# Six token scatters of a batch dealt out over the next batch, with three smaller moves

## The chip, the cores and the metric

The kernel runs on one core of a Trainium2 chip. A core has five engines with an instruction queue each: TensorE (PE in the profile) for matrix products and transposes, VectorE (DVE), ScalarE (ACT), GpSimd (POOL), and SyncE (SP), which only starts DMA transfers. An engine works its queue in order. It waits for others on semaphores. The metric is the device time of one run in microseconds, and the median of several runs is compared. Fewer is better.

## The reference

The input `x` has 8 batches of 256 tokens with 128 features. Three residual steps follow each other:

- `x = x + attention(layernorm(x))`: causal attention with 16 heads of 64, an RMS norm inside, and a sigmoid gate on each head.
- `x = x + retention(layernorm(x), ctx)`: 16 heads of 8 with a decay mask. The kernel computes it as sums over a running state: outer products of keys and values are summed over the positions by triangular matrices, and each token's query reads the sum.
- `x = x + experts(layernorm(x))`: 12 experts with a hidden layer of 512 and a GELU. A token goes to its 3 best experts, with softmax weights over these three.

Everything is computed in float32. Where the kernel uses the faster fp32r products, each factor is split into a high and a low part and three products are summed.

## The kernel before

**Batches in steps.** A batch's attention runs in 8 steps, one for each pair of heads (`PAIRS`). Each engine has its own `step` function with the same step numbers, so that TensorE, VectorE and ScalarE work on neighbouring pairs at the same time: at step s there are the scores of pair s, the queries and keys of pair s+1, the turning of pair s-1 (`turn`) and the weighing of pair s-2 (`weigh`). The work of three batches is interleaved: `cur` has its attention, `prev` its output projection and retention, `older` the end of its routing. Batches 1 to 6 as `cur` are six passes of a loop (`Fori(0, B - 2)`), and batch 0 and batch 7 are written out.

**A step's main ring.** TensorE writes the scores of two heads into banks of `sc` (`scores`); VectorE takes the row maxima (`maxima`, tile `nmx`); ScalarE takes the exponentials (`probs`); TensorE transposes them into `tb` (`turn`) together with `rg`, the reciprocal of the row sum times the gate, which VectorE computes in `ratio`; ScalarE evicts them (`pT_out`); TensorE weighs the values (`weigh`); VectorE scales the outcome into `oT` (`scale_out`, `v_norm`). The head 1 of all pairs uses the same bank, so the scores of pair s+1 wait for ScalarE's exponentials of pair s.

**Retention of `prev`.** In step 2 TensorE projects the attention's output (`project`), in step 3 VectorE forms the first residual and centres it (`first_residual`, tile `xn2`). GpSimd rotates it into queries (`queries`, tile `qt`). In steps 4 and 5 TensorE forms four state products (`state`), VectorE multiplies each by the queries (`read_state`, tile `prod`), and GpSimd sums the product over 8 elements in three additions (`retained`). `deviation` is a reciprocal square root in 13 small VectorE instructions that depend on each other; the second one (`brs`) belongs to `prev` and stands at the end of step 4, the third (`brs3`) in step 7. `second_residual` in step 6 needs all four sums and `brs`.

**Routing and scatters.** In step 7 and the two steps after it the best three experts and the slots of each token are found (`route_a`, `choose`, `route_b`, `route_c`). GpSimd packs the rows (`pack`) and sends them by six indirect DMAs into the table `tokens_by_expert` in device memory (`dispatch`), two halves of the batch times three experts. Lines 527 to 536 pace them by waits on the next batch's steps. After them GpSimd's queue comes to `queries` of the next batch.

**The next batch's x.** `x_T` transposes the next batch's normalised x into a half of bank `zb` in step 3, behind `weigh`. ScalarE evicts it (`xT_out`), and the next queries and keys (`qk_of`) may overwrite the bank only after that.

**The experts.** 35 tiles of 256 slots are computed, the first 7 (`EARLY`) before the last batches' tokens are needed. SyncE loads for each tile the up weights, the down weights and the tokens (`load`) into six buffers (`DEPTH`), all counted by one semaphore `ld_e`. From tile 6 on a load waits until the results of the tile six earlier are ready (`f_y`). TensorE turns the tokens, multiplies up and down; VectorE makes the low parts (`tokens`), copies the result rows (`row_i`) and forms the results (`results`), scaled by the weight that stands in the token's row in `xg`. GpSimd scatters them in two DMAs per tile. The first tiles are interleaved with the last batch's retention and routing. VectorE also plans which tile is which expert's (`early_plan` in steps 2 to 4 of batch 7, `late_plan`). For batch 7 GpSimd forms keys and two products into `wkv_sb` (line 540) between the sums of batch 6.

Of the kernel before, what the change touches and what calls it, by code (L numbers as in the profile page):

```python
# [11 lines left out]
ALU = mybir.AluOpType  # L12
# [3 lines left out]
P = 128  # L16
# [62 lines left out]
def decoder(nc, x, ctx, norm_w, wq, wkv, wout, wg, f_wg, f_wup, f_bup, f_wdown, f_bdown, tables, out):  # L79
    with ExitStack() as stack:  # L80
# [128 lines left out]
        row_i = sb("row_i", [P, DEPTH, HALVES], I32)  # L209
        bdn_sb = sb("bdn_sb", [P, E, D])  # L210
# [50 lines left out]
        ld_e = [sem(f"ld_e{u}") for u in range(DEPTH)]  # L261
        scattered = [sem(f"scattered{u}") for u in range(DEPTH)]
# [17 lines left out]
        pe_CNT, v_hit, v_filled, v_slot, v_pad, v_first, v_plan, v_fin = (sem(n) for n in ("pe_CNT", "v_hit", "v_filled", "v_slot", "v_pad", "v_first", "v_plan", "v_fin"))  # L280
        f_T, f_hi, f_w, f_xg, f_up, f_gelu, f_dn, f_y, f_out = (
# [38 lines left out]
        def _(sp):  # L320
# [20 lines left out]
            def load(n, table, k):  # L341
                u = n % DEPTH
                if n >= DEPTH:

                    sp.wait_ge(f_y, n - DEPTH + 1)
# [3 lines left out]
                sp.dma_start(wdn_sb[:, u, :, :], dn_v[bass.ds(e, 1)].rearrange("a p c d -> p (a c) d")).then_inc(ld_e[u], 16)  # L349
# [6 lines left out]
                sp.dma_start(xg[:, u, :, :], xs[bass.ds(r, SLOTS), :].rearrange("(a p) w -> p a w", p=P)).then_inc(ld_e[u], 16)  # L356

# [34 lines left out]
        def _(pool):  # L392
# [104 lines left out]
            def dispatch(b, pace=None):  # L497
# [4 lines left out]
                carry(1)  # L502
                for n in range(T * TOPK):
                    if pace is not None and n:
                        pace(n)
                        carry(3 + n)
                    t, k = divmod(n, TOPK)
                    pool.indirect_dma_start(  # L508
                        out=xs, out_offset=bass.IndirectOffsetOnAxis(ap=slot_i[:, t, k:k + 1], axis=0),
                        in_=packed[:, t, k, :], in_offset=None).then_inc(dispatched, 16)  # L510
# [6 lines left out]

            outer(0)
            with pool.Fori(0, B - 2) as i:
                queries((i, 0))  # L520
                for t in range(T):
                    retained((i, 0), t)
                keep((i, 0))
                pack((i, 0))
                outer((i, 1))

                def pace(n):
                    cur = (i, 2)
                    if n in (1, 4):
                        pool.wait_ge(v_nm, at(cur, PAIRS, 3 + n // 4))  # L530
                    if n in (2, 5):
                        pool.wait_ge(a_P, at(cur, PAIRS, 3 + n // 4))
                    if n == 3:
                        pool.wait_ge(v_norm, at(cur, PAIRS, 1))
# [11 lines left out]
            def pace_last(n):  # L546
                if n == 2:
                    queries(B - 1)
                    retained(B - 1, 0)
                if n == 5:  # L550
                    keep(B - 1)

            dispatch(B - 2, pace_last)
            pack(B - 1)
            dispatch(B - 1)

            for n in range(TILES):
# [4 lines left out]
                for a in range(HALVES):  # L562
# [3 lines left out]
                        bounds_check=TOPK * N - 1, oob_is_err=False).then_inc(scattered[u], 16)  # L566

# [914 lines left out]
```

## Time and profile before

| | us |
|---|---|
| median of 3 runs | 538.7 (538.11 to 540.05) |
| the profiled execution | 536.87 |
| its span | 535.1 |
| TensorE busy | 473.6 (89%) |
| VectorE busy | 397.5 (74%) |
| ScalarE busy | 340.0 (64%) |
| GpSimd busy | 280.4 (52%) |
| a pass of the loop | 44.3 |

The span is the time from the first to the last instruction of the profiled execution. Busy time is an average over stages that have different limits: the loop over the batches lies between 66 and 331 us, the last batch with the first tiles up to about 432 us, then come tiles at 3.43 us each. The mean granted clock of TensorE is 0.977 of full speed. The page's chain of waits follows the work that ended last back to its start: 45% of the span are TensorE, 25% VectorE, 11% GpSimd, 11% time in which nothing is waited for.

### The profile page before, as it was taken

The page shows a single profiled execution, that of the slowest core. Times are in us where ns is not written, and L with a number is a line of the kernel's source. Part 1 is how long each engine was busy: PE and PEld are TensorE (multiplying, and loading weights), DVE is VectorE, ACT ScalarE, POOL GpSimd, SP SyncE. Part 2 cuts the span into 40 slices and gives each one's busy share as a digit, 9 for nine tenths or more (in the row PEclk, how much of TensorE's full clock was granted, in tenths as well). Part 3 has the DMA queues.
Part 4 walks back from the last instruction along what each step waited for, and adds up shares of the span by engine and source line. Part 5 has one row for each costly group of instructions (what it writes and reads, how often), then busy time and mean ns, then how long its engine had stood idle before and what let it go on. Part 6 is the DMA issues. An engine that isn't in the chain of part 4 may idle for free.

```text
span 535.1 us, 12676 instructions
## 1 busy us (share of the span) xinstructions
PE 473.6 (89%) x3683; PEld 390.5 (73%) x3683; DVE 397.5 (74%) x1324; ACT 340.0 (64%) x1012; POOL 280.4 (52%) x432
## 2 busy tenths in 40 slices
PE   2879999998999999899899999858896899999990
PEld 1657786885887677678587677636675899999990
DVE  4675577887988887888798888877798465555557
ACT  3568866865875776586587577526445567777760
POOL 3400024386187258437628726852464886666664
PEclk9999999999999999999999999978997999999997
DMA  8300000000000001000000000007554787777776
GB/s 271 96 2 1 1 1 2 2 30 10 0 15 25 0 6 34 0 0 30 10 0 15 25 0 11 30 2 205 160 167 105 223 251 225 215 221 219 217 217 164
DMA packets 58196, 42.87 MB, mean 80 GB/s; under 512 B 5059, under 2 KB 51447, under 8 KB 58160
## 3 DMA queue, kind: packets, MB, share of 16 engines
q1 hardware_dynamic: 53904, 35.42, 23.6%
q0 software_dynamic: 3824, 6.49, 3.7%
q10 hardware_dynamic: 432, 0.53, 0.4%
q8 instruction: 16, 0.26, 0.2%
q14 instruction: 20, 0.16, 0.1%
HBM read 31.70 MB, written 12.16 MB: 82 GB/s over the span
## 4 chain that ended last, share of the span: by engine, by line
PE 45%; DVE 25%; POOL 11%; issue 11%; ACT 5%; DMA 1%; DVEq 1%; POOLq 0%; ACTq 0%
PE zb L740 5%; PE ob L994 5%; PE sc L779 5%; POOL tokens_by_expert L508 5%; PE ob L808 4%; PE zb L994 4%; PE sc L740 3%; PE tb_a L740 3%; PE xb L882 3%; DVE nmx L1106 3%; DVE prod L1169 2%; PE xb L857 2%; PE tb_b L740 2%; POOL spare_p L486 2%; ACT p_sb L606 2%
## 5 line engine op out<-in xcount | busy, mean ns | idle before, releaser
L597 ACT ACTIVATE qk<-zb 128x512 f32<-128x512 f32 x64 | 38.2, 598 | 76.8 <-PE zb L740 76.8
L563 POOL DMA_INDIRECT results_by_token<-y_sb,row_i x70 | 70.1, 1002 | 25.0 <-issue 24.4
L486 POOL TENSOR_TENSOR spare_p<-tri 128x1 f32<-128x1 f32 x94 | 25.7, 273 | 102.5 <-DVE xn L1187 66.9
L604 ACT ACTIVATE p_sb<-sc,nmx 128x128 f32<-128x128 f32 x128 | 47.0, 367 | 31.2 <-DVE nmx L1106 30.6
L779 PE MATMUL sc<-qk 64*128 64x256 f32 (+1 forms) x512 | 61.3, 359 | 0.2 <-ACT qk L597 0.2
L606 ACT ACTIVATE p_sb<-sc,nmx 128x256 f32<-128x256 f32 x128 | 61.0, 476 | 0.0
L508 POOL DMA_INDIRECT tokens_by_expert<-packed,slot_i x48 | 53.4, 1113 | 8.5 <-issue 7.4
L808 PE MATMUL ob<-pT,v_sb 128*64 128x256 f32 (+1 forms) x512 | 57.0, 344 | 0.9 <-DVE oT L1124 0.9
L779 PEld LDWEIGHTS sc<-qk 64*128 64x128 f32 x512 | 45.5, 192 | 15.8 <-issue 10.0
L808 PEld LDWEIGHTS ob<-pT,v_sb 128*64 128x64 f32 x512 | 31.6, 138 | 20.0 <-issue 9.1
L1106 DVE TENSOR_REDUCE nmx<-sc 128x2 f32<-128x512 f32 x64 | 43.5, 679 | 0.0
L1124 DVE TENSOR_TENSOR oT<-ob,pT 128x256 f32<-128x256 f32 x64 | 26.8, 419 | 22.0 <-PE ob L808 22.0
L472 POOL TENSOR_TENSOR sum<-prod 128x256 f32<-128x256 f32 x30 | 21.9, 729 | 39.7 <-DVE prod L1169 39.7
L1119 DVE TENSOR_TENSOR rg<-rr,gate 128x256 f32<-128x256 f32 x64 | 39.3, 615 | 2.2
L613 ACT ACTIVATE pT<-tb_b 128x512 f32<-128x512 f32 x64 | 39.8, 622 | 0.0
L613 ACT ACTIVATE pT<-tb_a 128x512 f32<-128x512 f32 x64 | 39.2, 612 | 0.4 <-PE tb_b L797 0.4
L740 PE MATMUL zb<-xT_hi,wqk_hi 128*128 128x256 f32 x112 | 37.2, 332 | 1.9 <-ACT xN_hi L585 1.9
L693 ACT ACTIVATE hT<-sc,bup_sb 128x256 f32<-128x256 f32 x72 | 28.4, 474 | 11.7 <-PE sc L740 11.7
L994 PE MATMUL zb<-wdn_sb,hT 128*128 128x128 f32 x288 | 35.4, 276 | 0.1
L1169 DVE TENSOR_TENSOR prod<-xb,qt 128x512 f32<-128x512 f32 x30 | 20.7, 688 | 19.4 <-PE xb L882 10.7
L994 PEld LDWEIGHTS zb<-wdn_sb,hT 128*128 128x128 f32 x288 | 34.0, 193 | 0.3 <-ACT hT L693 0.3
L439 POOL TENSOR_TENSOR kq<-xn,tab 128x256 f32<-128x256 f32 x8 | 5.9, 744 | 54.0 <-DVE xn L1140 53.8
(272 smaller groups left out, 1456.4 us busy)
## 6 DMA issues: line engine op xcount, KB each, us to landing
wup_sb<-in_L_ffn_Wup SPq DMA_DIRECT2D x35, 256.0 KB, 3.0
wdn_sb<-in_L_ffn_Wdown SPq DMA_DIRECT2D x35, 256.0 KB, 3.4
xg<-tokens_by_expert SPq DMA_DIRECT2D x35, 130.0 KB, 3.5
tokens_by_expert<-padding SPq DMA_DIRECT2D x12, 260.0 KB, 3.7
results_by_token<-y_sb,row_i POOLq DMA_INDIRECT x70
wkv_sb<-in_L_attn_Wkv SPq DMA_DIRECT2D x2, 512.0 KB, 6.2
ctx_b<-in_ctx SPq DMA_DIRECT2D x8, 128.0 KB, 2.1
out<-x_all SPq DMA_DIRECT2D x4, 256.0 KB, 2.3
```

What stands on the lines that cost most here:

```text
L508: pool.indirect_dma_start(out=xs, out_offset=bass.IndirectOffsetOnAxis(ap=slot_i[:, t, k:k + 1], axis=0), in_=packed[:, t, k, :], in_offse ...
L563: pool.indirect_dma_start(out=ys, out_offset=bass.IndirectOffsetOnAxis(ap=row_i[:, u, a:a + 1], axis=0), in_=y_sb[:, u, a, :], in_offset=None,
L597: act.activation(qk[:, :, :].rearrange("p h j -> p (h j)"), zb[:, :], ACT.Copy).then_inc(a_qk, 1)
L604: act.activation(p_sb[:, w, h, 0:P], sc[:, k, S:S + P], ACT.Exp, bias=nmx[:, w, 0, n:n + 1], accum_out=total[:, w, 0, h:h + 1])
L606: act.activation(p_sb[:, w, h, P:3 * P], sc[:, k, 0:S], ACT.Exp, bias=nmx[:, w, 1, n:n + 1], accum_out=total[:, w, 1, h:h + 1]).then_inc(a ...
L613: ins = act.activation(pT[:, s % 2, h, :], tb[h][:, :], ACT.Copy)
L740: ins = pe.matmul(o, lhs[l], rhs[m], start=(n == 0), stop=(last and n == 2), skip_group_check=True)
L779: ins = pe.matmul(sc[:, score_bank(w, h), o:o + n], qk[r, 0, t * P:(t + 1) * P], qk[r, 1, 0:n], start=False, stop=(t == 0), skip_group_che ...
L808: ins = pe.matmul(ob[h * DH:(h + 1) * DH, t * P:S], v_sb[:, t, 2 * s + h, :], pT[:, s % 2, h, t * S:(2 + t) * P], start=(t == 0), stop=(t ...
L994: ins = pe.matmul(ffn_out(n)[:, a * D:(a + 1) * D], hT[:, n % 2, k, a * P:(a + 1) * P], wdn_sb[:, u, k, :], start=(k == 0), stop=(k == HC ...
L1106: dve.tensor_reduce(nmx[:, w, 1, :], sc[:, w:w + 2, 0:S], AX.X, ALU.max, negate=True).then_inc(v_nm, 1)
L1119: dve.tensor_tensor(rg[:, s % 2, :, :].rearrange("p t (h d) -> p t h d", h=2), bc(rr[:, :, :], 3, DH), bc(gate[:, :, 2 * s:2 * s + 2], 3, ...
```

## The change

- `dispatch` is cut into `begin` (the waits) and `send` (one DMA). Scatter 0 goes out at once, 1 after the next batch's first `oT`, 2 after its maximum of pair 3 (`first_half`). 3, 4 and 5 go out in the batch after, behind `queries` and behind each half of the sums. The first batch stands ahead of the loop, which has five passes on GpSimd.
- In the tail the scatters of tiles 0 and 1 stand between those of batch 6.
- `x_T` stands ahead of `weigh` in step 3.
- `ratio` of pair 5 stands at the end of step 5, and the second root behind it.
- The down weights have a semaphore of their own (`ld_d`) and wait for the down product of the buffer's tile (`f_dn`). The other two loads wait for a new `f_row`, which VectorE gives behind the copies of `row_i` and of the new tile `weight`.

```
@@ SyncE, load(n)
-                    sp.wait_ge(f_y, n - DEPTH + 1)
+                    sp.wait_ge(f_row, n - DEPTH + 1)
...
-                sp.dma_start(wdn_sb[:, u, :, :], ...).then_inc(ld_e[u], 16)
...
                 sp.dma_start(xg[:, u, :, :], ...).then_inc(ld_e[u], 16)
+                if n >= DEPTH:
+                    sp.wait_ge(f_dn, n - DEPTH + 1)
+                sp.dma_start(wdn_sb[:, u, :, :], ...).then_inc(ld_d[u], 16)
@@ GpSimd
+            def first_half(b, cur):
+                begin(b)
+                send(b, 0)
+                pool.wait_ge(v_norm, at(cur, PAIRS, 1))
+                carry(4)
+                send(b, 1)
+                pool.wait_ge(v_nm, at(cur, PAIRS, 4))
+                carry(5)
+                send(b, 2)
+            def batch(b, older):
+                queries(b)
+                if older is not None:
+                    send(older, 3)
+                for t in range(T):
+                    retained(b, t)
+                    if older is not None:
+                        send(older, 4 + t)
+                keep(b)
+                pack(b)
+                outer(after(b))
+                first_half(b, after(after(b)))
             outer(0)
-            with pool.Fori(0, B - 2) as i:
...
-                dispatch((i, 0), pace)
+            batch(0, None)
+            with pool.Fori(0, B - 3) as i:
+                batch((i, 1), (i, 0))
             keys(B - 1, B - 2, 4)
             queries(B - 2, 8)
+            send(B - 3, 3)
             retained(B - 2, 0)
+            send(B - 3, 4)
             for t in range(T):
                 products(t, kv_last).then_inc(p_kv, 1)
             retained(B - 2, 1)
+            send(B - 3, 5)
             keep(B - 2)
             pack(B - 2)
...
+            begin(B - 2)
+            for n in range(3):
+                send(B - 2, n)
+            queries(B - 1)
+            send(B - 2, 3)
+            retained(B - 1, 0)
+            scatter(0)
+            send(B - 2, 4)
+            keep(B - 1)
+            send(B - 2, 5)
+            scatter(1)
+            pack(B - 1)
+            dispatch(B - 1)
+            for n in range(2, TILES):
+                scatter(n)
@@ ScalarE up_high, TensorE turn_tokens
-                wait_ge(ld_e[u], (n // DEPTH + 1) * 48)
+                wait_ge(ld_e[u], (n // DEPTH + 1) * 32)
@@ TensorE step: x_T(nxt) ahead of weigh; down(n)
+                pe.wait_ge(ld_d[u], (n // DEPTH + 1) * 16)
@@ VectorE step
-                if ... and (s != 2 if cur is not None else s < 1):
+                if ... and (s not in (2, 6) if cur is not None else s < 1):
                     ratio(*w, link)
...
                     if s in (4, 5):
                         read_state(prev, s - 4, 1)
-                    if s == 4:
+                if cur is not None and s == 5:
+                    ratio(cur, 5, link)
+                if prev is not None:
+                    if s == 5:
                         deviation(link, brs)
@@ VectorE tokens, results
                 dve.tensor_copy(row_i[:, u, :], xg[:, u, :, D].bitcast(I32))
+                dve.tensor_copy(weight[:, u, :], xg[:, u, :, D + 1]).then_inc(f_row, 1)
...
-  tensor_scalar(y_sb[:, u, a, :], y_sb[:, u, a, :], xg[:, u, a, D + 1:D + 2], None, ALU.mult)
+  tensor_scalar(y_sb[:, u, a, :], y_sb[:, u, a, :], weight[:, u, a:a + 1], None, ALU.mult)
```

## Rows read from the trace of the kernel before

**Rows 1.** GpSimd's timeline in a later pass: start us, us, engine, operation, count, wait before.
```profile
209.74 1.08 POOL L508 DMA_INDIRECT tokens_by_expert<-packed,slot_i  x1 [0.16 <-issue]
210.85 0.74 POOL L439 TENSOR_TENSOR kq<-xn,tab 128x256 f32<-128x256 f32 x1
...
221.03 0.73 POOL L472 TENSOR_TENSOR sum<-prod 128x256 f32<-128x256 f32 x1 [3.49 <-DVE prod L1169]
```

**Rows 2.** TensorE's timeline in the same pass.
```profile
200.39 3.74 PE L857 MATMUL xb<-wout_sb,oT 128*128 128x128 f32 x32
...
219.48 0.33 PE L797 MATMUL tb_a<-ident,rg 128*128 128x128 f32 x1 [0.77 <-DVE rg L1119]
...
226.16 0.92 PE L779 MATMUL sc<-qk 64*128 64x256 f32 x8
```

**Rows 3.** VectorE's timeline in the same pass.
```profile
215.76 0.25 DVE L1145 TENSOR_SCALAR brs<-bmv 128x2 f32<-128x2 f32 x1
...
218.78 0.18 DVE L1118 RECIPROCAL rr<-total 128x4 f32<-128x4 f32 x1
...
222.23 0.69 DVE L1169 TENSOR_TENSOR prod<-xb,qt 128x512 f32<-128x512 f32 x1 [0.95 <-PE xb L882]
...
223.94 0.41 DVE L1105 TENSOR_REDUCE nmx<-sc 128x2 f32<-128x256 f32 x1
...
228.51 0.16 DVE L1145 TENSOR_SCALAR brs<-bmv 128x2 f32<-128x2 f32 x1
...
230.88 0.18 DVE L1192 TENSOR_TENSOR lg<-xb,brs 128x24 f32<-128x24 f32 x1
```

**Rows 4.** TensorE's timeline in the loop's first pass.
```profile
68.11 3.74 PE L857 MATMUL xb<-wout_sb,oT 128*128 128x128 f32 x32
...
85.15 0.49 PE L792 MATMUL tb_b<-ident,p_sb 128*128 128x128 f32 x3
86.57 0.33 PE L797 MATMUL tb_a<-ident,rg 128*128 128x128 f32 x1 [0.94 <-DVE rg L1119]
...
88.10 0.50 PE L882 MATMUL xb<-kv_hi,tri_r 128*128 128x512 f32 x1 [0.29 <-DVE prod L1169]
```

**Rows 5.** VectorE's timeline in the first pass.
```profile
91.03 0.41 DVE L1105 TENSOR_REDUCE nmx<-sc 128x2 f32<-128x256 f32 x1
```

**Rows 6.** TensorE's timeline: long gaps of four places, first tokens, experts.
```profile
33.86 0.28 PE L773 MATMUL sc<-mask,ident 128*128 128x256 bf16 x1 [2.21 <-ACT p_sb L606]
...
346.68 0.33 PE L797 MATMUL tb_a<-ident,rg 128*128 128x128 f32 x1 [1.82 <-DVE rg L1119]
...
360.76 0.46 PE L797 MATMUL tb_a<-ident,rg 128*128 128x128 f32 x1 [4.76 <-DVE rg L1119]
...
374.62 0.38 PE L970 MATMUL sc<-ident,xg 128*128 128x128 f32 x2
...
404.34 0.18 PE L905 MATMUL xb<-hit,tri 128*128 128x12 bf16 x1 [2.41 <-DVE hit L1207]
...
432.01 0.41 PE L970 MATMUL sc<-ident,xg 128*128 128x128 f32 x2 [0.77 <-DVE wup_lo L1381]
```

**Rows 7.** Busy time in a stretch: from:to, us, engines' busy us, clock, DMA.
```profile
360.70:364.10 3.40, 3.34 (x13) 2.10 (x14) 1.96 (x5) 2.43 (x10) 1.42 (x3) 0.52 0.31 98
```

**Rows 8.** VectorE's timeline in batch 7, steps 4 and 5.
```profile
351.06 0.69 DVE L1169 TENSOR_TENSOR prod<-xb,qt 128x512 f32<-128x512 f32 x1 [0.98 <-PE xb L882]
...
355.38 1.88 DVE L1046 SCALAR_TENSOR_TENSOR nwt<-nwa,brs 128x2 f32<-128x2 f32 x1
...
358.07 0.17 DVE L1335 TENSOR_TENSOR begun<-whole,ends 128x12 f32<-128x12 f32 x1
```

**Rows 9.** GpSimd's timeline in batch 7.
```profile
353.38 3.86 POOL L463 TENSOR_TENSOR wkv_sb<-kt,ctx_b 128x1024 f32<-128x1024 f32 x2
```

**Rows 10.** SyncE's transfers at the start of the experts.
```profile
362.73 0.37 SPq L356 DMA_DIRECT2D xg<-tokens_by_expert  x1
```

**Rows 11.** VectorE's timeline in the experts.
```profile
420.52 0.17 DVE L1385 COPY row_i<-xg 128x2 int32<-128x2 int32 x1 [3.35 <-DMA results_by_token<-y_sb,row_i]
```

More of the change, by code:

```diff
@@ L209, in decoder @@
         row_i = sb("row_i", [P, DEPTH, HALVES], I32)
+        weight = sb("weight", [P, DEPTH, HALVES])
         bdn_sb = sb("bdn_sb", [P, E, D])
@@ L261, in decoder @@
         ld_e = [sem(f"ld_e{u}") for u in range(DEPTH)]
+        ld_d = [sem(f"ld_d{u}") for u in range(DEPTH)]
         scattered = [sem(f"scattered{u}") for u in range(DEPTH)]
@@ L280, in decoder @@
         pe_CNT, v_hit, v_filled, v_slot, v_pad, v_first, v_plan, v_fin = (sem(n) for n in ("pe_CNT", "v_hit", "v_filled", "v_slot", "v_pad", "v_first", "v_plan", "v_fin"))
+        f_row = sem("f_row")
         f_T, f_hi, f_w, f_xg, f_up, f_gelu, f_dn, f_y, f_out = (
@@ L356, in load @@
                 sp.dma_start(xg[:, u, :, :], xs[bass.ds(r, SLOTS), :].rearrange("(a p) w -> p a w", p=P)).then_inc(ld_e[u], 16)
+                if n >= DEPTH:
+                    sp.wait_ge(f_dn, n - DEPTH + 1)
+                sp.dma_start(wdn_sb[:, u, :, :], dn_v[bass.ds(e, 1)].rearrange("a p c d -> p (a c) d")).then_inc(ld_d[u], 16)
             sp.wait_ge(v_first, 1)
@@ L495, in pack, with send, begin @@
                 ins.then_inc(p_pack, 1)
-            def dispatch(b, pace=None):
+            def send(b, n):
+                t, k = divmod(n, TOPK)
+                pool.indirect_dma_start(
+                    out=xs, out_offset=bass.IndirectOffsetOnAxis(ap=slot_i[:, t, k:k + 1], axis=0),
+                    in_=packed[:, t, k, :], in_offset=None).then_inc(dispatched, 16)
+            def begin(b):
                 if b == B - 1:
@@ L502, in dispatch @@
                 carry(1)
+            def dispatch(b):
+                begin(b)
                 for n in range(T * TOPK):
[L504 to L510, printed above, removed]
+                    send(b, n)
             def keep(b):
@@ L516, in keep @@
                 pool.tensor_copy(x_all[:, bass.ds(tile_of(b, 0), T), :], x2b[:, :, :]).then_inc(p_keep, 1)
-            outer(0)
-            with pool.Fori(0, B - 2) as i:
[L520 to L534, printed above, removed]
-                dispatch((i, 0), pace)
+            def first_half(b, cur):
+                begin(b)
+                send(b, 0)
[17 more added lines that the diff above has]
+                first_half(b, after(after(b)))
+            outer(0)
+            batch(0, None)
+            with pool.Fori(0, B - 3) as i:
+                batch((i, 1), (i, 0))
             keys(B - 1, B - 2, 4)
             queries(B - 2, 8)
+            send(B - 3, 3)
             retained(B - 2, 0)
+            send(B - 3, 4)
             for t in range(T):
@@ L542, in _, with scatter @@
             retained(B - 2, 1)
+            send(B - 3, 5)
             keep(B - 2)
             pack(B - 2)
[L546 to L557, printed above, removed]
+            def scatter(n):
                 u = n % DEPTH
@@ L698, in up_high @@
                 u = n % DEPTH
-                act.wait_ge(ld_e[u], (n // DEPTH + 1) * 48)
+                act.wait_ge(ld_e[u], (n // DEPTH + 1) * 32)
                 act.activation(wup_hi[:, n % 2, :], wup_sb[:, u, :], ACT.Copy).then_inc(f_w, 1)
@@ L933, in step @@
                     logits(prev)
-                if (w := lagged(cur, prev, s, 2)) and (cur is not None or s < 2):
-                    weigh(*w)
                 if s == 3 and nxt is not None:
@@ L938, in step @@
                     x_T(nxt)
+                if (w := lagged(cur, prev, s, 2)) and (cur is not None or s < 2):
+                    weigh(*w)
                 if cur is not None:
@@ L966, in turn_tokens @@
                 u = n % DEPTH
-                pe.wait_ge(ld_e[u], (n // DEPTH + 1) * 48)
+                pe.wait_ge(ld_e[u], (n // DEPTH + 1) * 32)
                 wait(pe, f_xg, n)
@@ L1239, in step @@
             def step(cur, prev, nxt, older, s, link):
-                if (w := lagged(cur, prev, s, 1)) and (s != 2 if cur is not None else s < 1):
+                if (w := lagged(cur, prev, s, 1)) and (s not in (2, 6) if cur is not None else s < 1):
                     ratio(*w, link)
@@ L1396, in results @@
                 for a in range(HALVES):
-                    ins = dve.tensor_scalar(y_sb[:, u, a, :], y_sb[:, u, a, :], xg[:, u, a, D + 1:D + 2], None, ALU.mult)
+                    ins = dve.tensor_scalar(y_sb[:, u, a, :], y_sb[:, u, a, :], weight[:, u, a:a + 1], None, ALU.mult)
                 ins.then_inc(f_y, 1)
```

1 line of the change is left out of this document (removed).

## The prediction, made before the result was known

> **What bounds the kernel now.** I read the page first: its chain of waits is mostly TensorE and VectorE, with a piece on GpSimd's scatters. Then I opened one attention batch in the timelines, engine by engine, then the first pass of the loop, then the last attention batch, and last the experts.
>
> On GpSimd [rows 1] the six scatters of one batch end just as `queries` of the next begins: the row at 210.85 carries no wait mark, so the engine went straight from scatter to rotation. The reader is to see that the queue, not the data, holds `queries` back. Later the same engine waits 3.49 us for a product, so it has room there.
>
> On TensorE and VectorE [rows 2, 3] I measure a pass from the start of `project` (200.39) to the row maximum of pair 6 (`nmx`, 223.94): 23.55 us. In step 4 VectorE computes the second root (215.76 to the next instruction at 218.78: 3.02 us), and TensorE waits 0.77 us for `rg` behind it (219.48). From the product at 222.23 VectorE goes without a gap into `rr`, `rg` and, 1.71 us later, `nmx` of pair 6. The scores of pair 7 start 2.22 us after that `nmx` (226.16), because one score bank must first be emptied by ScalarE's exponentials of pair 6.
>
> The first pass is the natural experiment [rows 4, 5]: no scatter stands ahead of its `queries`. There the distance is 91.03 - 68.11 = 22.92 us. So early queries, with the root left in step 4, are worth 0.63 us a pass.
>
> **Term 1 and 2, the loop: queries sooner, root moved.** GpSimd now sends one scatter at the start, one after the first `oT`, one after pair 3's maximum, and three between the sums. `queries` then finds the engine as free as in the first pass, so I take the first pass for steps 2 to 4 of every pass. One scatter takes some 1.1 us of the queue [rows 1], and it stands in front of the first sum, the third sum and `keep`; the cover is the 3.49 us that GpSimd waits for the third product, and if that cover were gone each scatter could cost its 1.1 us once a pass.
>
> Without the root in step 4, TensorE's `rg` transposes could start when those of `p` are in, at 85.15 + 0.33 = 85.48 instead of 86.57: 1.1 us. The wait of 0.29 marked at 88.10 and the restart around it go too, about 0.4. So the last state matmul, and with it the last product, comes 1.5 us sooner than in the first pass. That product stands 1.71 us ahead of `nmx` as in a later pass: 91.03 - 1.71 - 1.5 = 87.82.
>
> Now the root comes between `rg` of pair 5 and `nmx` of pair 6, and nothing on VectorE covers it there: the engine's idle time of step 5 lies before that product, not behind it. The root's price is bounded by two rows of the same 13 instructions: 2.37 us where GpSimd is quiet (228.51 to 230.88) and 3.02 us beside GpSimd's sums (215.76 to 218.78) [rows 3]. In its new place the long first sum has already held up `rg`, and only the two short sums are left beside it, so I take 2.6, nearer to the quiet row.
>
> `nmx` of pair 6 then comes at 87.82 + 1.71 + 2.6 = 92.13, which is 24.02 us after `project`. Against 23.55 that is 0.47 later in each of five passes, against 22.92 it is 1.10 later in the first: together +3.45 us. With the root at 2.37 it is +2.1, at 3.02 it is +6.0. What is late next is TensorE: it reaches the scores of pair 7 1.5 us sooner than now and gets the bank 1.1 us later. So the waits of steps 4 and 5 go, and one wait of about 2.6 us stands before the scores of pair 7.
>
> **Term 3, the clock.** One long wait is worse than several short ones, if the granted clock falls behind it. Four gaps of the trace are as long or nearly: 1.82 us (346.68), 2.21 (33.86), 2.41 (404.34) and 4.76 (360.76) [rows 6]. After the first, third and fourth the matmuls run at half rate, after the second they don't. The stretch behind 360.76 was granted 0.52 over 3.4 us, which is the 1.2 GHz level for nearly all of it [rows 7], so such a fall loses up to 1.7 us; some of it falls on waits, and I take 1.4. Of six passes I let four fall (two in three of the gaps up to 2.41): +5.6 us. The ends are 0 and 6 x 1.4 = 8.4.
>
> **Term 4, the last attention batch.** Here the root costs far more now. From the product at 351.06 to the plan of the first tiles at 358.07 are 7.0 us [rows 8], of which the product's own share is 0.6; the root's rest is 6.4, because two of its links wait for GpSimd's two products of 3.86 us (one link takes 1.88) [rows 8, 9]. TensorE waits 4.76 us for the `rg` behind it [rows 6]. After the change two scatters fewer stand ahead of this batch's keys and queries, 1.5 us with a little lost, and the root is gone from here: 360.76 - 1.5 - 6.4 = 352.9. GpSimd's two products start at about the same time as before (353.38: two scatters fewer ahead, two more between). So `rg` meets them: unheld 352.9, behind one of them (1.93) 354.8, behind both 356.7. I take one: 6.0 sooner. Of that the root takes 2.6 back in step 5, and the shorter wait spares half-clock matmuls worth up to 1.4, of which I count 0.6: -4.0 us. The ends are 4.1 - 2.6 = -1.5 and 7.9 - 2.6 + 1.4 = -6.7.
>
> The loads of the first token tile wait for the last scatter of batch 5, which now comes behind the last sum of batch 6. Its issue at 362.73 [rows 10] moves to about 364, while the first use, at 374.62 [rows 6], moves to about 370.6. The load still has over 6 us. If a scatter landed that much later, the experts would start late by the rest.
>
> **Term 5, the experts.** The scatters of tiles 0 and 1 now go out between those of batch 6, so `row_i` no longer waits 3.35 us for one of them [rows 11]. But TensorE shows only the last of that, 0.77 us at 432.01 [rows 6], with some tenths of smaller waits ahead: -1.1 us. The ends are -0.5 and -2. Behind that point TensorE has no waits, so the loads that no longer wait for results gain nothing there. The new copy of `weight` comes with each `row_i` (0.17 us each, row of 420.52) [rows 11]. Five of them lie where VectorE is the bound, at most 0.85, at least nothing when pipelined: +0.4.
>
> **Edits at nothing.** The x turned ahead of the weighing: ScalarE evicts it only behind its exponentials and `pT`, so it waits in its bank as now; the two transposes move the weighing back by 0.3 us, and that is hidden by VectorE's `centre`. Uncovered it would cost 0.3 a pass (a transpose is 0.33, row 219.48) [rows 2], and if ScalarE did come sooner it would gain as much. Splitting the loads by buffer: the down weights are loaded last, and used last.
>
> **The sum.** 3.45 + 5.6 - 4.0 - 1.1 + 0.4 = +4.3 us. The profiled execution took 536.87 us (535.1 of span and 1.8 around it), which is 1.8 under the median of 538.7; the sum is made on its rows and I put the same difference on the median: 543.0 us.
>
> **The rivals.**
> 1. *The clock holds in the loop.* Term 3 is nothing: 538.7 - 1.25 = 537.4 us. For it: the gap of 2.21 us that was followed by full rate. Against: two of three comparable gaps.
> 2. *Every pass falls.* Six falls: 538.7 - 1.25 + 8.4 = 545.8 us. For it: passes are alike, and so may be their gaps. Against: 2.21 us again. The Trainium skill ("TensorE: Matmul & The Clock Gate", section "HAM oscillation — how this bites in real kernels") describes such a loop, which idles in each pass and so begins each burst at half clock; by that rule this would be the outcome, and the trace bears it out for three gaps and not for one.
> 3. *Faster: the stall of the last batch decides.* In batch 7 `rg` gets ahead of GpSimd's two products, and the 4.76 us wait goes whole: -6.7 instead of -4.0, with the clock held in the loop: 3.45 - 6.7 - 1.1 + 0.4 = -3.9, 534.8 us. It decides from the point where `rg` of pair 4 is in before about 353 us. For it: 352.9 by the sum above. Against: the margin is a tenth, and the plan's own instructions meet GpSimd's sums.
> 4. *The root is hidden after all* is held in the lower end of the range: it needs TensorE to be late by over 2 us at pair 7 for another reason, and no row shows one.
>
> **How the numbers follow.** Forecast 0.42, rival 1 0.26, rival 2 0.12, rival 3 (with 4) 0.20. About 0.5% (2.7 us) is what a measurement can tell from no change. Rival 3 is faster by more than that, and a little of rival 1: 0.22. Rival 1 and the forecast with two falls or fewer are the same: 0.28. The rest of the forecast and rival 2 are slower: 0.50. The range reaches from rival 3 (534.8) past rival 2 (545.8) by part of the root's upper bound: 534.6 to 547.0; the forecast's own range, three to five falls with the root between 2.4 and 2.8, is 540 to 546.
>
> **What would show it.** `queries` starts some 1.7 us sooner after `project`; no wait for `rg` in step 5; the 13 instructions of the root stand between `rg` of pair 5 and `nmx` of pair 6; one gap of about 2.6 us on TensorE before the scores of pair 7, with the granted clock of the loop below 1; project to `nmx` of pair 6 near 24.0. In batch 7 the wait of 4.76 is gone or under 1. The forecast is wrong if that gap is under 1.5 us, if the clock stays at full rate, or if the root hides.

## The result, and the profile after

The changed kernel takes 553.94 us (median of 10 runs, 552.14 to 558.82) where the kernel before takes 538.9: ratio 1.028, 95% interval 1.024 to 1.032. That is slower, as forecast, but by 15 us instead of 4, and outside the range. The profiled execution took 552.23 us, of which 550.5 are the span; before it was 536.87 and 535.1.

I cut each span at the starts of `project` in the timeline of TensorE. The first project ends the start, each further one ends a pass, and behind the last one lies the tail. Here are the first three of the changed kernel (start, duration, engine and line, operation, count):

```profile
68.88 3.74 PE L883 MATMUL xb<-wout_sb,oT 128*128 128x128 f32 x32
...
115.50 3.74 PE L883 MATMUL xb<-wout_sb,oT 128*128 128x128 f32 x32
...
160.33 3.74 PE L883 MATMUL xb<-wout_sb,oT 128*128 128x128 f32 x32
```

The first pass takes 46.62 us, the second 44.83. The same cut for every kernel of this study, in us:

| kernel | start | six passes of the loop | sum | batch 7 | tail | span |
|---|---|---|---|---|---|---|
| before | 68.11 | 43.68, then 44.3 five times | 265.22 | 46.24 | 155.53 | 535.1 |
| changed | 68.88 | 46.62, 44.83, 44.85, 46.32, 47.64, 47.71 | 277.97 | 46.30 | 157.35 | 550.5 |
| root_home | 68.77 | 43.97, then 43.50 five times | 261.46 | 46.04 | 158.33* | 534.6 |
| root_only | 68.11 | 47.72, 45.62, 47.11, 45.65, 47.06, 47.13 | 280.29 | 44.74 | 155.56 | 548.7 |
| gap_filled | 68.86 | 45.16, then 44.87 five times | 269.49 | 46.43 | 157.82* | 542.6 |
| tokens_first | 68.12 | 46.62, 47.55, 47.61, 47.71, 46.29, 46.30 | 282.08 | 45.78 | 156.22 | 552.2 |
| late_products | 68.12 | 46.63, 47.50, 47.60, 47.69, 46.28, 46.32 | 282.02 | 45.19 | 156.67 | 552.0 |
| root_split | 68.16 | 42.88, then 42.85 five times | 257.14 | 45.42 | 158.38* | 529.1 |
| best_a | 68.11 | 42.89, then 42.86 five times | 257.18 | 44.82 | 155.49 | 525.6 |
| best_b | 68.92 | 42.87, then 42.85 five times | 257.14 | 44.34 | 155.50 | 525.9 |
| deal_only | 68.13 | 43.98, then 43.51 five times | 261.52 | 45.90 | 158.25* | 533.8 |
| root_late | 68.96 | 44.50, then 44.21 to 44.42 | 266.28 | 45.93 | 155.73 | 536.9 |

(* in these the last project itself ran at half clock, in whole or in part: 4.58 or 5.44 us instead of 3.81.)

So of the 15.4 us of span, 12.75 come from the loop, 0.77 from the start, 0.06 from batch 7 and 1.82 from the tail. Where TensorE waits in the changed kernel (who waited, for whom: us in total, times, longest):

```profile
PE sc L799 <- ACT p_sb L632: 20.3, 10, 2.5
PE tb_a L823 <- DVE rg L1146: 6.2, 2, 4.8
PE sc L996 <- DVE wup_lo L1411: 4.9, 2, 3.3
PE sc L996 <- DMA xg<-tokens_by_expert: 3.1, 2, 2.3
PE xb L908 <- DVE prod L1196: 0.7, 1, 0.7
```

In the kernel before TensorE waits for `prod` and for `rg` [rows 2] in each later pass:

```profile
214.39 0.50 PE L882 MATMUL xb<-kv_hi,tri_r 128*128 128x512 f32 x1 [0.72 <-DVE prod L1169]
```

These waits are gone from the loop: the two `rg` waits and the `prod` wait of 0.7 us that are left lie in batch 7. In their place the scores wait for `p_sb`, ten times, and six of these are the long one. The first pass on VectorE shows why:

```profile
88.60 0.69 DVE L1196 TENSOR_TENSOR prod<-xb,qt 128x512 f32<-128x512 f32 x1 [0.70 <-PE xb L908]
...
89.41 0.97 DVE L1146 TENSOR_TENSOR rg<-rr,gate 128x256 f32<-128x256 f32 x1
90.31 0.36 DVE L1172 TENSOR_SCALAR brs<-bmv 128x2 f32<-128x2 f32 x1
...
92.67 0.16 DVE L1074 SCALAR_TENSOR_TENSOR brs<-nwt,nwy 128x2 f32<-128x2 f32 x1
92.96 0.42 DVE L1132 TENSOR_REDUCE nmx<-sc 128x2 f32<-128x256 f32 x1
```

The root, whose instructions number 12 and not the 13 given ahead of the result, stands from 90.31 to 92.96, 2.65 us, between `rg` of pair 5 and `nmx` of pair 6. The row maximum comes 24.08 us after project. That the dealing out did its part is read from GpSimd in the fourth pass:

```profile
212.66 0.98 POOL L505 DMA_INDIRECT tokens_by_expert<-packed,slot_i  x1 [0.15 <-issue]
213.98 0.72 POOL L445 TENSOR_TENSOR kq<-xn,tab 128x256 f32<-128x256 f32 x1 [0.33 <-DVE xn L1167]
```

`queries` now waits for its data, 0.33 us, and starts 8.80 us after project (at 205.18) instead of 10.46 [rows 1]. TensorE in the first pass again:

```profile
92.17 0.28 PE L799 MATMUL sc<-mask,ident 128*128 128x256 bf16 x1
94.98 0.28 PE L799 MATMUL sc<-mask,ident 128*128 128x256 bf16 x1 [2.53 <-ACT p_sb L632]
```

One wait of 2.53 us, the same to 0.02 in all six passes. What follows it is not the same. Eight microseconds behind each of the six waits (stretch: its length; busy time and instructions of PE, PEld, DVE, ACT, POOL; granted clock; DMA share, GB/s):

```profile
95.00:103.00 8.00, 8.00 (x56) 7.00 (x56) 6.82 (x32) 5.88 (x21) 0.11 (x1) 0.79 0.01 2
141.60:149.60 8.00, 8.00 (x69) 6.69 (x71) 7.26 (x38) 7.04 (x26) 0.12 (x1) 1.00 0.00 0
186.50:194.50 8.00, 8.00 (x69) 6.69 (x71) 7.25 (x38) 7.03 (x26) 0.06 (x1) 1.00 0.00 0
231.30:239.30 8.00, 8.00 (x56) 6.99 (x56) 6.82 (x32) 5.88 (x21) 0.11 (x1) 0.79 0.00 0
277.60:285.60 8.00, 8.00 (x43) 6.78 (x45) 5.80 (x30) 5.89 (x21) 0.12 (x1) 0.60 0.00 0
325.30:333.30 8.00, 8.00 (x43) 6.74 (x45) 5.75 (x29) 5.85 (x21) 0.08 (x1) 0.59 0.00 0
```

PE is busy all 8 us in each row, yet does 69 matmuls at clock 1.00, 56 at 0.79 and 43 at 0.60. The four passes with a clock below 1 are the four long ones in the table. I call such a stretch at the lower of the two levels, 1.2 instead of 2.4 GHz, a fall of the clock.

### The profile page after: what moved, and what is told of

Read it like the earlier page. It is cut to its first block, busy times and chain, and to the rows that moved or that the text cites. A ratio compares the mean times of both kernels' runs of the same rounds, so it can differ in the third digit from the quotient of the medians.

```text
span 550.5 us, 12658 instructions
## 1 busy us (share of the span) xinstructions
PE 484.9 (88%) x3683; PEld 402.7 (73%) x3683; DVE 402.3 (73%) x1359; ACT 339.0 (62%) x1012; POOL 264.1 (48%) x409
## 2 busy tenths in 40 slices
DMA packets 58197, 42.88 MB, mean 78 GB/s; under 512 B 5059, under 2 KB 51447, under 8 KB 58160
## 4 chain that ended last, share of the span: by engine, by line
PE 59%; DVE 15%; ACT 9%; issue 7%; POOL 6%; DMA 3%; SPq 1%; DVEq 0%; POOLq 0%; ACTq 0%
PE zb L766 8%; PE sc L805 6%; PE ob L834 6%; PE xb L883 5%; PE ob L1021 5%; PE zb L1021 5%; PE xb L908 4%; PE sc L766 4%; PE tb_a L766 3%; PE tb_a L818 3%; PE tb_b L818 3%; PE tb_b L766 2%; ACT p_sb L632 2%; ACT pT L639 2%; ACT p_sb L630 2%
## 5 line engine op out<-in xcount | busy, mean ns | idle before, releaser
L492 POOL TENSOR_TENSOR spare_p<-tri 128x1 f32<-128x1 f32 x71 | 14.3, 202 | 150.4 <-DVE xn L1214 76.1
L505 POOL DMA_INDIRECT tokens_by_expert<-packed,slot_i x48 | 48.4, 1008 | 8.9 <-issue 7.6
L799 PE MATMUL sc<-mask,ident 128*128 128x256 bf16 x128 | 27.7, 286 | 20.3 <-ACT p_sb L632 20.3
L1146 DVE TENSOR_TENSOR rg<-rr,gate 128x256 f32<-128x256 f32 x64 | 42.8, 669 | 2.2
L1133 DVE TENSOR_REDUCE nmx<-sc 128x2 f32<-128x512 f32 x64 | 43.5, 679 | 0.0
L818 PE MATMUL tb_a<-ident,p_sb 128*128 128x128 f32 x192 | 34.5, 292 | 0.4 <-ACT pT L639 0.4
L1021 PE MATMUL ob<-wdn_sb,hT 128*128 128x128 f32 x272 | 34.8, 283 | 0.0
```

The lines of the kernel that those rows point to most:

```text
L505: pool.indirect_dma_start(out=xs, out_offset=bass.IndirectOffsetOnAxis(ap=slot_i[:, t, k:k + 1], axis=0), in_=packed[:, t, k, :], in_offse ...
L818: pe.transpose(tb[h][:, k * P:(k + 1) * P], p_sb[:, s % 2, h, k * P:(k + 1) * P], ident[:, :])
L1021: ins = pe.matmul(ffn_out(n)[:, a * D:(a + 1) * D], hT[:, n % 2, k, a * P:(a + 1) * P], wdn_sb[:, u, k, :], start=(k == 0), stop=(k == HC ...
L1133: dve.tensor_reduce(nmx[:, w, 1, :], sc[:, w:w + 2, 0:S], AX.X, ALU.max, negate=True).then_inc(v_nm, 1)
L1146: dve.tensor_tensor(rg[:, s % 2, :, :].rearrange("p t (h d) -> p t h d", h=2), bc(rr[:, :, :], 3, DH), bc(gate[:, :, 2 * s:2 * s + 2], 3, ...
```

## The experiments

Theory A: the root's new place opens the gap, and the fall of the clock behind it makes most of the loss. The rivals are named with each run.

**root_home: the root back in step 4, all else as changed.**

```diff
-                    if s == 5:
+                    if s == 4:
                         deviation(link, brs)
```

> The changed kernel with only the second root back in step 4, ahead of prod(1,0). Theory A (the root's new place makes the loop's loss: it opens the 2.53 us gap ahead of the scores of pair 7, and the clock falls behind it): every later pass falls to the 43.7 us that the first pass of the kernel before took, so six passes lose 278.0 - 262.2 = 15.8 us, the granted clock of the loop is 1.00, and the last attention batch loses the root's 2.6 us in step 5 but gets its step 4 longer, together -1 +/- 1: about 537 us. Theory B (the scatters dealt between the sums make it, by holding VectorE and GpSimd): the passes stay over 44.5 us and the time over 547 us.

Measured: 535.45 us, ratio to before 0.9938 (0.9908 to 0.9967). A steady pass on TensorE:

```profile
156.24 3.74 PE L883 MATMUL xb<-wout_sb,oT 128*128 128x128 f32 x32
...
174.51 0.33 PE L823 MATMUL tb_a<-ident,rg 128*128 128x128 f32 x1 [0.74 <-DVE rg L1146]
176.04 0.50 PE L908 MATMUL xb<-kv_hi,tri_r 128*128 128x512 f32 x1 [0.29 <-DVE prod L1196]
...
199.74 3.73 PE L883 MATMUL xb<-wout_sb,oT 128*128 128x128 f32 x32
```

The gap of 2.53 us is gone, the two small waits of step 5 are back, the loop's clock is 1.00, and each pass but the first is 0.8 us shorter than before. Theory B falls: the dealt scatters don't make the loop's loss. One moved call costs the changed kernel 277.97 - 261.46 = 16.5 us of its loop.

**root_only: the kernel before, with only that call moved.**

```diff
-                    if s == 4:
-                        deviation(link, brs)
+                if cur is not None and s == 5:
+                    ratio(cur, 5, link)
+                if prev is not None:
+                    if s == 5:
+                        deviation(link, brs)
```

> The kernel before with only the second root moved from step 4 to the end of step 5. Theory A: a gap of about 2.5 us ahead of the scores of pair 7 in each pass, passes of 45.4 +/- 0.4 us where the clock holds (44.3 + 2.6 for the root in step 5 - 0.77 and 0.29 for the waits that go - rounding) and 1.5 to 2.9 more where it falls; six passes some +13 to +18, the last attention batch up to 4 us shorter: about 549 us (545 to 555). Theory B: within 2 us of the kernel before.

Measured: 551.26 us, ratio 1.0241 (1.0199 to 1.0282). The gap stands in each pass:

```profile
142.71 0.28 PE L773 MATMUL sc<-mask,ident 128*128 128x256 bf16 x1 [2.54 <-ACT p_sb L606]
```

The passes in which the clock held take 45.62 and 45.65 us. The other four are 1.4 to 2.1 us longer. The loop alone accounts for the loss (15.07 us, where the span grew by 13.6). Batch 7 gains 1.5 us, where up to 4 were expected, and the tail nothing.

**gap_filled: ten matmuls in the gap.** They multiply constants into a bank that is overwritten before it is read.

```diff
+                if cur is not None and prev is not None and s == 7:
+                    pe.wait_ge(v_ret, at(prev, 4, 4))
+                    for _ in range(10):
+                        pe.matmul(xb[:, :], xT_hi[:, 0:P], wv_hi[:, 0:512], start=True, stop=True)
                 if cur is not None:
                     scores(cur, s)
```

> The changed kernel with ten more matmuls (of constants, into a bank that nobody reads before it is written again) in each pass ahead of the scores of pair 7, where TensorE waits 2.53 us; they add some 2.4 us of work into that wait. Theory A (6.9 and 3.4 us at half clock behind the gaps cost 8.9 us in the loop): no gap over 0.6 us there, granted clock 1.00 in all six passes, each of them 44.8 +/- 0.3 us: 553.9 - 8.9 = 545.0 us (543 to 547). Rival (the half clock isn't paid for, or comes whatever stands in the gap): unchanged at 553 to 556, or later by what the matmuls take.

Measured: 543.5 us, 10.4 less than the changed kernel, with more work. First TensorE at the gap, then one window over the whole loop:

```profile
92.16 2.58 PE L943 MATMUL xb<-wv_hi,xT_hi 128*128 128x512 f32 x10
94.58 0.68 PE L799 MATMUL sc<-mask,ident 128*128 128x256 bf16 x2
```

```profile
69.00:338.00 269.00, 265.78 (x2032) 206.35 (x2031) 220.40 (x740) 183.61 (x594) 132.15 (x207) 1.00 0.03 10
```

In the first pass the scores of pair 7 start at 95.19, in the changed kernel at 95.20: the root is as late as there. But the clock stays at 1.00 and each later pass takes 44.87 us. This separates the two parts of those 16.5 us: 277.97 - 269.49 = 8.5 us are the clock, and 269.49 - 261.46 = 8.0 us are the root's place at full clock. Against the kernel before only 4.3 of the 8.0 show, because the earlier queries give 265.22 - 261.46 = 3.8 back.

**tokens_first: the scatters of tiles 0 and 1 behind the last token scatters.**

```diff
             retained(B - 1, 0)
-            scatter(0)
             send(B - 2, 4)
             keep(B - 1)
             send(B - 2, 5)
-            scatter(1)
             pack(B - 1)
             dispatch(B - 1)
-            for n in range(2, TILES):
+            for n in range(TILES):
```

> The changed kernel with the scatters of the first two expert tiles behind the last batch's token scatters again, as in the kernel before (all else as changed). Theory A (these two, between the token scatters of batch 6, delay their landing, so that the slots of batch 7 wait 0.97 us for it and its scatters start 1.5 us later): that wait goes, the last batch's scatters start at 28.5 us behind the last project (now 29.97), the waits of row_i for its tile's scatter come back (3.35 us in the kernel before), and from the last project to the end takes 155.5 to 156.3 us instead of 157.35: 552.3 to 552.8 us. Rival (the order of the loads, with the down weights behind the results, makes the tail's loss): from the last project to the end stays 157.0 or more, 553.5 to 555 us.

Measured: 551.83 us, tail 156.22 us. The times of its four executions (547.62 to 554.95) go with their granted clocks (0.961 for the shortest, 0.946 for the longest), so they decide nothing; the tail is where theory A put it. But the theory isn't shown by that. late_products and root_late, below, keep the changed order of these scatters and have tails of 156.67 and 155.73; in neither does the slots' wait of 0.97 us appear. That wait stands in one profiled execution alone. VectorE, on the other hand, waits 4.0 us again for the scatters of `row_i` here, and the tail isn't longer for it. TensorE shows what ends last, in the kernel before, the changed kernel and tokens_first:

```profile
420.37 0.44 PE L970 MATMUL sc<-ident,xg 128*128 128x128 f32 x2 [1.42 <-DMA xg<-tokens_by_expert]
...
436.11 0.44 PE L996 MATMUL sc<-ident,xg 128*128 128x128 f32 x2 [2.29 <-DMA xg<-tokens_by_expert]
...
437.68 0.44 PE L994 MATMUL sc<-ident,xg 128*128 128x128 f32 x2 [2.21 <-DMA xg<-tokens_by_expert]
```

It is the token load of the first late tile, which waits for the last token scatter to land. `row_i` was waiting beside that. The first late tile starts 40.80 us behind the last project in the kernel before, 42.96 in the changed kernel, 41.70 in tokens_first and 41.68 in root_late; from there to the end it takes 114.73, 114.39, 114.52 and 114.05 us. So the changed kernel lost its time ahead of that tile, and the wait of `row_i` is worth some tenths behind it.

**late_products: GpSimd's two products of batch 7's keys behind the second pair of sums.**

```diff
-            for t in range(T):
-                products(t, kv_last).then_inc(p_kv, 1)
             retained(B - 2, 1)
             send(B - 3, 5)
+            for t in range(T):
+                products(t, kv_last).then_inc(p_kv, 1)
```

> The changed kernel with GpSimd's two products for the last batch's keys (3.86 us) put behind the second pair of sums of batch 6 instead of between the two pairs. Theory A (in batch 7 the tile plan's last instruction, 4.61 us in the changed kernel and 0.23 in the kernel before, is held by these two products, and TensorE's wait of 4.83 us for rg is that hold): the instruction takes under 1.2 us, the wait for rg falls under 1 us, and from project of batch 6 to project of batch 7 takes 41.5 to 44.5 us instead of 46.3: about 550.4 us (549 to 552). Rival (the stall only moves: the products hold the root or the second residual instead): the wait for rg goes, a wait of 2 us or more comes at the scores of pair 7 or at the first experts, 553 to 555 us.

Measured: 553.6 us. The changed kernel first, VectorE and then GpSimd in batch 7:

```profile
365.62 4.61 DVE L1374 TENSOR_SCALAR first_plan<-rows,base 128x7 int32<-128x7 f32 x1
370.14 0.16 DVE L1145 RECIPROCAL rr<-total 128x4 f32<-128x4 f32 x1
370.34 0.42 DVE L1146 TENSOR_TENSOR rg<-rr,gate 128x256 f32<-128x256 f32 x1
```

```profile
365.31 0.99 POOL L505 DMA_INDIRECT tokens_by_expert<-packed,slot_i  x1
366.32 3.86 POOL L469 TENSOR_TENSOR wkv_sb<-kt,ctx_b 128x1024 f32<-128x1024 f32 x2
```

The plan's last instruction (0.23 us before, at 359.93) starts beside the scatter and ends when both products have ended. With the products late, VectorE, GpSimd and TensorE show:

```profile
375.89 4.58 DVE L1074 SCALAR_TENSOR_TENSOR nwy<-nwt,nwy 128x2 f32<-128x2 f32 x1
```

```profile
375.57 0.99 POOL L505 DMA_INDIRECT tokens_by_expert<-packed,slot_i  x1 [0.16 <-issue]
376.59 3.86 POOL L469 TENSOR_TENSOR wkv_sb<-kt,ctx_b 128x1024 f32<-128x1024 f32 x2
```

```profile
383.71 0.40 PE L799 MATMUL sc<-mask,ident 128*128 128x256 bf16 x1 [6.87 <-ACT p_sb L632]
```

The plan is free (its last instruction takes 0.23 us), but now one link of the root is held for 4.58 us, and the wait at the scores of pair 7 is 6.87 us. The rival holds: the stall moved. Batch 7 is 1.1 us shorter, less than the 1.8 to 4.8 of theory A.

**root_split: the 12 links of the root cut in three**, six behind `prod(0,0)`, four behind `prod(1,0)`, two behind the scaling of pair 3, in VectorE's idle time of steps 4 and 5. The new `root_part`, not shown, holds the same 12 instructions.

```diff
                     if s in (4, 5):
                         read_state(prev, s - 4, 0)
+                        root_part(link, s - 4)
...
+                    if s == 5:
+                        root_part(link, 2)
                     if s in (4, 5):
                         read_state(prev, s - 4, 1)
...
-                    if s == 5:
-                        deviation(link, brs)
```

> The changed kernel with the second root's 12 links cut in three and put where VectorE is idle in steps 4 and 5: six behind prod(0,0), four behind prod(1,0), two behind the scaling of pair 3. Theory A (the root costs only where it stands, VectorE has 0.97 + 1.3 + 0.7 us idle there): no gap of 2.5 us ahead of the scores of pair 7, rg waits of step 5 under 0.4 us, passes of 42.8 us (42.4 to 43.3; 43.5 with the whole root in step 4), clock 1.00 in the loop, batch 7 near 43.6 us, the tail 157.4 as in the changed kernel: 528.5 us (526 to 532). Rival (three interruptions hold up as much as the one): passes of 43.5 us or more, 535 us or more.

Measured: 529.71 us, ratio 0.9837 (0.9805 to 0.9869). VectorE, then TensorE, in a steady pass:

```profile
209.02 0.33 DVE L1177 TENSOR_SCALAR brs<-bmv 128x2 f32<-128x2 f32 x1
...
210.89 0.16 DVE L1183 SCALAR_TENSOR_TENSOR nwy<-nwt,nwy 128x2 f32<-128x2 f32 x1
211.09 0.42 DVE L1151 TENSOR_TENSOR oT<-ob,pT 128x256 f32<-128x256 f32 x1
...
214.65 0.14 DVE L1181 SCALAR_TENSOR_TENSOR nwa<-nwy 128x2 f32<-128x2 f32 x1
...
217.15 0.69 DVE L1209 TENSOR_TENSOR prod<-xb,qt 128x512 f32<-128x512 f32 x1 [0.19 <-DVE brs L1183]
```

```profile
212.24 0.49 PE L908 MATMUL xb<-kv_hi,tri_r 128*128 128x512 f32 x1 [0.45 <-DVE prod L1209]
...
220.55 0.60 PE L799 MATMUL sc<-mask,ident 128*128 128x256 bf16 x2
```

Both masks of pair 7 stand in one row without a wait, and 0.45 us is the only wait over 0.25 in a steady pass. A pass takes 42.85 us: 0.65 less than with the whole root in step 4, and 2.0 less than in the changed kernel at full clock. Batch 7 is 0.9 us shorter than in the changed kernel, not the 2.7 that were expected; the tail is 1.0 longer, with its project at half clock.

**best_a and best_b: root_split, late_products and tokens_first together; best_b with the loads in the old order as well.**

```diff
-                    sp.wait_ge(f_row, n - DEPTH + 1)
+                    sp.wait_ge(f_y, n - DEPTH + 1)
...
-                if n >= DEPTH:
-                    sp.wait_ge(f_dn, n - DEPTH + 1)
-                sp.dma_start(wdn_sb[:, u, :, :], ... ).then_inc(ld_d[u], 16)
```

(The last line moves up behind the load of `wup_sb`, on `ld_e`, and the waits for `ld_e` and `ld_d` follow.)

> The root cut in three, the two products for the last batch's keys late, and the scatters of the first two tiles behind the last batch's token scatters. If the three gains add (loop as with the root cut in three alone, batch 7 another 1 to 4 us shorter, tail 156.2 us): 525.5 us (523 to 528). If the late products meet the second residual where the root no longer covers it: batch 7 no shorter than with the cut root alone, 527 to 530 us.

> The same with the loads of the experts in the order of the kernel before: up and down weights ahead of the tokens, waiting for the results, one semaphore for all three. Theory A (of the 0.7 us that the tail still loses with the tokens' scatters first, the cause is the down weights, loaded behind the tokens that wait for the last scatter): from the last project to the end 155.5 us instead of 156.2, 0.7 us under the run beside it. Rival (the order of the loads is free): the same within 0.3 us.

Measured: best_a 527.63 us, ratio 0.981 (0.9785 to 0.9836); best_b 528.29, ratio 0.983 (0.9804 to 0.9857). Their tails are 155.49 and 155.50 us, so the order of the loads shows no price, as its rival said; the medians differ by 0.7 us the other way, which is within their spread. As best_a's tail had the lower granted clock (0.84 against 0.96 over its first 42 us), a price of some tenths could still hide. The time of best_a lies in the ranges of both its expectations, so the parts decide. The gains didn't add in batch 7: it is 0.6 us shorter than in root_split, not 1 to 4, and best_b, whose code is the same there, differs from best_a by 0.5. VectorE and TensorE of best_a show the stall in a third place:

```profile
352.86 4.97 DVE L1218 SCALAR_TENSOR_TENSOR x2b<-ret,brs,x1b 128x128 f32<-128x128 f32 x2
```

```profile
359.21 0.69 PE L913 MATMUL xb<-ident,xc 128*128 128x128 f32 x2 [4.13 <-DVE xc L1165]
```

Beside the same two products (353.81, 3.86 us) the second residual takes 4.97 us instead of 0.60. best_a has the lowest median here; it is 10 us under the kernel before.

**deal_only: the dealing out nearly alone**, the root in step 4, the next x turned behind the weighing, loads and tile scatters as before. `ratio` of pair 5 stays at the end of step 5, and the copy of the weights stays. Its edit is that of root_home and tokens_first, the loads of best_b, and the two lines of `x_T` behind `weigh` again.

> The kernel before with the dealing out of the token scatters as its only effective edit: root in step 4, next x turned behind the weighing, loads in the old order on one semaphore, first two tiles' scatters last (the copy of the weights stays, 0.16 us a tile). Theory A (the early queries alone make the passes short): passes of 43.6 us (43.4 to 43.8) where the kernel before takes 44.3, loop 3.5 us shorter, batch 7 near 46 us, tail 155.5 to 156.2: 533.4 us (532 to 535). Rival (turning the next x sooner made part of that gain): passes of 43.9 us or more, 535.5 us or more.

Measured: 537.23 us, ratio 0.9952 (0.992 to 0.9983). The loop came as expected, 43.51 us a pass. That equals root_home's, so turning the next x sooner is worth nothing in the loop. The time missed its range by 2 us. In the profiled execution (535.53 us, 2.1 over the forecast) that is the tail: 158.25 us, of which the last project at half clock makes 1.6 (5.44 us for 3.81). What lowered the clock there isn't shown.

**root_late: the whole root behind the maxima of pair 6.**

```diff
                     if s == 6:
+                        deviation(link, brs)
                         second_residual(prev, link)
...
-                    if s == 5:
-                        deviation(link, brs)
```

> The changed kernel with the second root whole, but behind the maxima of pair 6 in step 6, just ahead of the second residual that needs it. Theory A (in steps 5 and 6 VectorE has no idle time, so the root only chooses what it holds up): the wait of 2.53 us at the scores of pair 7 goes, and TensorE waits instead 1.2 to 2 us at the turning of the second residual (xc) in step 7; passes of 43.9 to 44.6 us where the clock holds, more where it falls; 539 us (534 to 547). Rival (behind the maxima it is hidden): passes of 43.0 us or less without a wait over 0.5 us in step 7, as with the root cut in three, near 530 us.

Measured: 539.3 us, ratio 1.0003 (0.9973 to 1.0032). The wait moves to `xc`:

```profile
140.26 0.43 PE L915 MATMUL xb<-ident,xc 128*128 128x128 f32 x2 [1.30 <-DVE xc L1167]
```

A pass takes 44.4 us, and the clock holds in all six. Three whole places of the root are now priced, at full clock: 43.5 us a pass in step 4, 44.4 in step 6, 44.84 at the end of step 5. Cut in three it is 42.85.

## Why the prediction was wrong, step by step

- **The loop's queries and the place of the root: right.** Forecast were `queries` 1.7 us sooner, a gap of 2.6 us, `nmx` 24.02 us after project, and +3.45 us in the loop. Measured are 1.66, 2.53, 24.08, and with the clock held (44.84 - 43.68) + 5 x (44.84 - 44.31) = +3.81. root_home and root_only show that the root's place makes this loss: put back in step 4 it is gone, and moved alone it comes.
- **The clock: the mechanism right, the count met partly by luck, the size wrong.** Four falls of six were forecast, and in the profiled execution four fell. But the same wait was followed by four falls in root_only, too, and by six in tokens_first and late_products, so the count isn't fixed and the agreement is in part luck. The failed step is "I take 1.4" for each: the four long passes exceed 44.84 by 1.78, 1.48, 2.80 and 2.87, together 8.9 us against 5.6 (and against the 8.4 that I took for the end with all six). I had priced every fall from one stretch [rows 7] and taken something off for waits. Behind the gap in the loop TensorE has work all the time, so nothing comes off. And in two passes the stretch at the 1.2 GHz level was much longer than the one I had read: a granted clock of 0.60 and 0.59 over the 8 us, where the other two have 0.79. The fall in the first batch, 0.77 us at the wait of 2.20 us at 33.85, was not in the sum: before, 2.21 us at the same place kept full rate [rows 6]. In tokens_first the six falls cost 13 us over 6 x 44.84. That is the case of rival 2, whose 545.8 us carried the same 1.4.
- **Batch 7: wrong, -4.0 forecast, +0.06 measured.** The wait for `rg` that was to be gone or under 1 us is 4.83 us, where it was 4.76. The failed step is "I take one" of GpSimd's two products as what holds `rg`. It was both, and the issue of a scatter ahead of them: `rg`'s transposes come 23.97 us after project instead of 27.43, so 3.46 sooner and not 6.0. The root took 2.57 back, as forecast. That leaves 0.9, and `nmx` of pair 6 stands at 32.45 instead of 33.07. The 0.6 us counted for spared half-clock matmuls came the other way: TensorE waits 1.83 us at the scores of pair 7 (381.32), and from 383.5 to 389.5 its granted clock is 0.50, where the kernel before has 1.00 at the same place. The weighing there shows it, first before, then changed:

```profile
371.63 0.87 PE L808 MATMUL ob<-pT,v_sb 128*64 128x256 f32 x8
...
385.71 1.55 PE L834 MATMUL ob<-pT,v_sb 128*64 128x256 f32 x8
```

This weighing starts 38.86 us after project instead of 38.30, so the lead is gone there. Rival 3, which rested on `rg` passing both products, never had its condition.
- **The experts: wrong, -1.1 + 0.4 forecast, +1.8 measured.** The wait of `row_i` went, as said. The failed step is that TensorE would gain from it: the load of the first late tile's tokens ends last there, whether `row_i` waits 4 us (tokens_first) or not at all (root_late). In the profiled execution that tile starts 2.16 us later after the last project, and only 0.34 us come back behind it: +1.82. The slots' wait of 0.97 us is a part of the 2.16; what made the rest isn't shown. Tails of the same code from 155.73 to 157.35, with the last project at full clock, show that it isn't a fixed price.
- **Edits at nothing: right in size.** The earlier x (root_home against deal_only) changes no pass by more than 0.03 us, and the split loads (best_a against best_b) don't change the tail. Why they cost nothing, which the prediction put down to VectorE's `centre` and to the order of use, no run tests.
- **The range** ended at 547.0. The missing 11 us are 4.1 of clock, 4.1 of batch 7, 2.5 of the tail and 0.4 of the loop. I added a gain in batch 7 and one in the tail to a loss that was itself under-sized; with both at nothing and the clock at its upper end, the sum would have come to 538.7 + 3.45 + 8.4 = 550.6.

## What to carry to other kernels

A chain of short dependent instructions has no price of its own, only that of its place: look for the idle stretches of its engine in the timeline, and cut it to fit them, rather than move it whole. Many short waits of the bound engine are better than one long one, if the granted clock falls behind the long one: price such a fall from a stretch in which the engine has work all the time. And before a gain is booked from a wait that goes, find which other wait ends beside it.

## What was not expected of the hardware

- TensorE's wait of 2.53 us was followed by a lower clock in four of six passes (changed, root_only) or in all six (tokens_first, late_products). In gap_filled, where the same time held matmuls, no pass had one, and the waits of 1.30 us in root_late lowered it in no pass. The Trainium skill ("TensorE: Matmul & The Clock Gate", section "HAM oscillation — how this bites in real kernels") tells of a kernel that waits in each round of its loop, longer than 2.53 us, and begins each round at half clock. The trace agrees in part: here it is some rounds, and which ones differs between executions of the same loop.
- One instruction of VectorE on 2 to 7 elements a partition took 4.58 and 4.61 us, beside a scatter's issue and two products on GpSimd (rows at 365.31 and 375.57). When late_products moved the products, the hold moved with them. The Trainium skill ("SBUF — State Buffer", section "🔬 SBUF: two separate sides") states that the two engines share a port pair, which a GpSimd instruction that reads SBUF and a VectorE instruction with two inputs there, or in a two-port mode, take as an exclusive lock: whichever starts first has it for the whole instruction, and the other fully blocks. The trace agrees with a full block, and both holds end within 0.1 us of the second product's end; that the ports are the cause no run shows. The hold reaches over three GpSimd instructions in a row here, while in the kernel before each of the two products held a link of the root of its own, the second for 1.88 us [rows 8].
